# Layer norm, recurrent attention branch and a four-layer decoder on one core: the branch's input handling and block structure rearranged

**Profiler page.** How to read it: one execution, slowest core, us unless ns; L and a number is a source line. 1 busy time by engine, 2 the same in 40 slices (tenths; PEclk the granted TensorE clock), 3 DMA queues, 4 the chain that set the end, 5 groups by cost and what they waited for, 6 DMA issues and landing times. The chain is left out here.

```text
span 3597.8 us, 52228 instructions
## 1 busy us (share of the span) xinstructions
PE 3028.2 (84%) x17704; PEld 1653.9 (46%) x17704; DVE 2295.9 (64%) x4622; ACT 1613.4 (45%) x2148; POOL 1619.0 (45%) x1670
## 2 busy tenths in 40 slices
PE   5776775889997978989988969899979689999898
PEld 2213212444444854444447834444448544444387
DVE  5336335777785547787765557868845577777654
ACT  3683783545453224455442235454532254554421
POOL 0000004768764017677661046676730176786510
PEclk9897897999998989999998979999989899999989
DMA  1000003001000011001000020010000110110001
GB/s 37 2 6 18 2 7 95 19 15 31 16 13 1 19 45 31 15 22 31 7 7 10 10 65 19 17 30 16 10 1 18 54 25 14 27 25 10 4 14 29
DMA packets 73345, 75.14 MB, mean 21 GB/s; under 512 B 16352, under 2 KB 50272, under 8 KB 73056
## 3 DMA queue, kind: packets, MB, share of 16 engines
q1 hardware_dynamic: 73056, 71.53, 7.8%
HBM read 24.81 MB, written 3.15 MB: 8 GB/s over the span
## 5 line engine op out<-in xcount | busy, mean ns | idle before, releaser
L669 ACT ACTIVATE probs<-banks 128x1024 f32<-128x1024 f32 (+1 forms) x512 | 496.6, 970 | 495.5 <-PE banks L824 486.7
L557 POOL TENSOR_TENSOR prob_sum<-prob_sum,probs 128x512 f32<-128x512 f32 (+3 forms) x640 | 677.6, 1059 | 26.3 <-POOL prob_sum L557 16.1
L502 DVE TENSOR_TENSOR prob_sum<-prob_sum,probs 128x512 f32<-128x512 f32 (+3 forms) x640 | 571.6, 894 | 76.6 <-POOL probs L545 40.6
L814 PE MATMUL banks<-query_room,key_room 64*128 64x512 f32 (+2 forms) x4608 | 582.1, 367 | 35.5 <-DMA shift<-maxrow 18.7
L844 PE MATMUL banks<-probs,values 128*64 128x512 f32 (+3 forms) x2560 | 497.4, 484 | 3.3 <-POOL probs L545 3.3
L814 PEld LDWEIGHTS banks<-query_room,key_room 64*128 64x128 f32 x4608 | 370.6, 189 | 260.8 <-issue 138.8
L1032 PE MATMUL banks<-key_room,query_room 128*128 128x512 f32 x1536 | 401.2, 412 | 17.1 <-DVE key_room L910 13.6
L476 DVE TENSOR_REDUCE earlier<-banks 128x1 f32<-128x512 f32 x512 | 328.2, 681 | 114.4 <-PE banks L755 112.8
L755 PE MATMUL banks<-key_room,query_room 64*128 64x512 f32 (+3 forms) x1536 | 319.6, 413 | 75.2 <-ACT query_room L604 28.8
L533 POOL TENSOR_TENSOR swapped<-swapped,sin 128x512 f32<-128x512 f32 x160 | 223.5, 1397 | 315.5 <-DMA swapped<-raw 315.5
L564 POOL TENSOR_TENSOR mixed<-mixed,recip 128x512 f32<-128x512 f32 x128 | 171.4, 1339 | 426.3 <-ACT recip L629 426.3
(11 more groups left out here) (179 smaller groups left out, 3909.6 us busy)
## 6 DMA issues: line engine op xcount, KB each, us to landing
swapped<-raw SPq DMA_DIRECT2D x640, 64.0 KB, 2.0
wgu<-in_wg_dram SPq DMA_DIRECT2D x32, 128.0 KB, 2.6
wgu<-in_wu_dram SPq DMA_DIRECT2D x32, 128.0 KB, 2.8
wd<-in_wd_dram SPq DMA_DIRECT2D x32, 128.0 KB, 3.1
shift<-maxrow SPq DMA_DIRECT2D x256, 2.0 KB
wq<-in_wq_pairs_dram SPq DMA_DIRECT2D x4, 512.0 KB, 3.5
wo<-in_wo_pairs_dram SPq DMA_DIRECT2D x4, 512.0 KB, 5.9
total<-in_x_dram SPq DMA_DIRECT2D x2, 512.0 KB, 4.2
```

Of the source, the lines that this page charges most:

```text
L502: dve.tensor_tensor(to, to, m.probs[s % PROBS][:, 0, column:column + HALF - q0], ALU.add).then_inc(m.s_add_v, 1)
L557: pool.tensor_tensor(to, to, m.probs[s % PROBS][:, 1, column:column + HALF - q0], ALU.add).then_inc(m.s_add_p, 1)
L669: act.activation(to[:, :, q0:HALF], scores[:, :].rearrange("p (k q) -> p k q", k=2)[:, :, q0:HALF], ACT.Exp, scale=1.0 / math.sqrt(HD)).th ...
L814: pe.matmul(scores[:, i * HALF + column:i * HALF + column + HALF - q0], stationary[rows, gp, t % 4 * P:(t % 4 + 1) * P], moving[rows, q0:H ...
```

**Starting point.**

| | us |
|---|---|
| median of 3 runs | 3602.8 |
| lowest and highest | 3594.08, 3604.77 |
| the profiled execution, its own time | 3599.52 |
| span of its core in the profile | 3597.8 |
| pass over the first batch, from its input's load to that of the second | 19.4 to 282.1 |
| decoder and end, from the load of the normalized input | 545.4 to 3597.8 |

**Task.**

```python
# x: (2, 1024, 128) fp32
xn = layernorm(x)
return x + attn(xn) + ffn(xn)

def attn(x):                       # 16 heads of 8
    sq, sk, sv = (lin(x, W, b) for the three)
    g = exp(-softplus(lin(x, Wg, bg)))
    M = g_t * M + k_t v_t^T        # a scan over the 1024 positions
    Hseq = q_t M
    Q, K = l2norm(lin(Hseq, Wq, bq)), l2norm(lin(Hseq, Wk, bk));  V = lin(x, Wv, bv)
    return lin(softmax(Q K^T * softplus(temp)) V, Wo, bo)

def ffn(x):                        # 4 layers
    x = clip(x + causal_attention(rms(x)))    # 16 heads of 64, rotary
    x = clip(x + mixture_of_8_experts(rms(x)))
```

**Modification.**

- One start block takes the place of the blocks for constants, branch weights, first input and decoder start. It issues the load of the first batch's input first, then seven loads that it waits for ("early"), then eight that it doesn't wait for ("late": other weights, the second batch's input, the rotary tables); the heads block waits for the late ones. It also normalizes the first batch and sets the decoder's constants.
- The second batch is normalized inside the full attention of the first: statistics on VectorE after its first chunk, the root on ScalarE at its exponential 24, the normalization after the second chunk.
- The normalized input stays on chip and the decoder reads it there; it is no longer stored and loaded.
- The branch's sum is stored in the full attention's last step without a wait; the decoder waits for it only where it first reuses the place (fifth head pair of its attention). Two semaphores outlive the blocks for this and are cleared at the end.
- The loop over the two batches becomes two copies of its instructions. Several buffers move into the decoder's `mixed` room.

```diff
+LATE = 8
...
+TOTAL_SLOT = 4
...
-def first_constants(nc, m, d):
...
-def decoder_start_block(nc, m, d):
-
-    with nc.Block() as block:
-        @block.sync
-        def _(sp):
-            for b in range(BATCH):
-                sp.dma_start(m.x[:, b, :, :], m.normed[b].rearrange("(t p) c -> p t c", p=P)).then_inc(m.s_load, 16)
-            sp.dma_start(m.cos[:, :], d["cos"]).then_inc(m.s_load, 16)
-            sp.dma_start(m.sin[:, :], d["sin"]).then_inc(m.s_load, 16)
-            sp.wait_ge(m.s_load, 16 * (BATCH + 2))
-
...
             def take(h):
...
+                if h == TOTAL_SLOT:
+                    act.wait_ge(m.s_sums, BATCH * 16)
...
+def lasting_tensors(m):
+    m.ident = m.sb("ident", [P, P])
+    m.eps = m.sb("eps", [P, 1])
+    m.shift_rows_of = [m.sb(f"shift{i}", [P, HALF], F32R) for i in range(SHIFTS)]
+    m.shift_one = m.sb("shift_one", [P, P], F32R)
+    m.ones = m.sb("ones", [P, HD])
+    m.cos, m.sin, m.causal = (m.sb(n, [P, w]) for n, w in (("cos", T), ("sin", T), ("causal", HALF)))
+    m.expert_no = m.sb("expert_no", [P, BATCH * TT, EXPERTS])
+    m.x = m.sb("x", [P, BATCH, TT, C])
+    m.mixed_room = m.sb("mixed", [P, MIXED * HALF])
+    m.total = [m.mixed_room[:, (TOTAL_SLOT + 2 * b) * HALF:(TOTAL_SLOT + 2 * b + 2) * HALF].rearrange("p (t c) -> p t c", c=C)
+               for b in range(BATCH)]
...
+    m.square = m.mixed_room[:, 0:2 * HALF].rearrange("p (t c) -> p t c", c=C)
+    m.bn, m.moments = m.sb("bn", [P, TT, 6]), m.sb("moments", [P, TT, 4])
+    m.widen_loaded = m.mixed_room[:, 8 * HALF:12 * HALF].rearrange("p (k n) -> p k n", n=P)
...
-def branch_weights_block(nc, m, d):
...
+def start_block(nc, m, d):
     with nc.Block() as block:
         @block.sync
         def _(sp):
-            loads = ((m.w_twice[:, :, :], d["w_twice"].rearrange("k c n -> c k n")), (m.b_twice[:, :], d["b_twice"]),
+            sp.dma_start(m.total[0], d["x"][0].rearrange("(t p) c -> p t c", p=P)).then_inc(m.s_load, 16)
+            early = ((m.w_twice[:, :, :], d["w_twice"].rearrange("k c n -> c k n")), (m.b_twice[:, :], d["b_twice"]),
                      (m.widen_loaded[:, :, :], d["widen"].rearrange("j p n -> p j n")),
-                     (m.sum_rows[:, :, :], d["sum_rows"].rearrange("j p n -> p j n")), (m.same_head[:, :], d["same_head"]),
-                     (m.stacker[:, :, :], d["stacker"].rearrange("g p n -> p g n")), (m.splits[:, :], d["splits"]),
-                     (m.w_turned[:, :, :], d["w_turned"].rearrange("k c n -> c k n")), (m.b_col[:, :], d["b_col"]),
-                     (m.b_row[:, :, :], d["b_row"].unsqueeze(0).broadcast_to([P, 2, C])), (m.temps[:, 0:1], d["temp_col"]),
-                     (m.temps[:, 1:1 + AH], d["temp_row"].unsqueeze(0).broadcast_to([P, AH])))
-            for to, source in loads:
-                sp.dma_start(to, source).then_inc(m.s_load, 16)
-            sp.wait_ge(m.s_load, 16 * len(loads))
+                     (m.temps[:, 0:1], d["temp_col"]), (m.temps[:, 1:1 + AH], d["temp_row"].unsqueeze(0).broadcast_to([P, AH])),
+                     (m.splits[:, :], d["splits"]), (m.sum_rows[:, :, :], d["sum_rows"].rearrange("j p n -> p j n")))
+            for to, source in early:
+                sp.dma_start(to, source).then_inc(m.s_load_wo, 16)
+            late = ((m.same_head[:, :], d["same_head"]), (m.stacker[:, :, :], d["stacker"].rearrange("g p n -> p g n")),
+                    (m.w_turned[:, :, :], d["w_turned"].rearrange("k c n -> c k n")), (m.b_col[:, :], d["b_col"]),
+                    (m.b_row[:, :, :], d["b_row"].unsqueeze(0).broadcast_to([P, 2, C])),
+                    (m.total[1], d["x"][1].rearrange("(t p) c -> p t c", p=P)), (m.cos[:, :], d["cos"]), (m.sin[:, :], d["sin"]))
+            for to, source in late:
+                sp.dma_start(to, source).then_inc(m.s_late, 16)
+            sp.wait_ge(m.s_load_wo, 16 * len(early))
+        @block.gpsimd
+        def _(pool):
+            pool.memset(m.ident[:, :], 0.0).then_inc(m.s_set, 1)
+            pool.memset(m.causal[:, :], 0.0).then_inc(m.s_set, 1)
+            pool.wait_ge(m.s_set, 2)
+            pool.affine_select(out=m.ident[:, :], in_=m.ident[:, :], compare_op=ALU.not_equal, fill=1.0, base=0,
+                               pattern=[[-1, P]], channel_multiplier=1).then_inc(m.s_set, 1)
+            pool.affine_select(out=m.causal[:, HALF - P:HALF], in_=m.causal[:, HALF - P:HALF], compare_op=ALU.is_ge, fill=FAR, base=0,
+                               pattern=[[-1, P]], channel_multiplier=1).then_inc(m.s_set, 1)
+            for e in range(EXPERTS):
+                pool.memset(m.expert_no[:, :, e:e + 1], float(e)).then_inc(m.s_set, 1)
+            pool.wait_ge(m.s_set, 4 + EXPERTS)
         @block.vector
         def _(dve):
-            dve.wait_ge(m.s_load, 16 * 12)
+            dve.memset(m.eps[:, :], EPS).then_inc(m.s_ones, 1)
+            dve.memset(m.ones[:, :], 1.0).then_inc(m.s_ones, 1)
+            for shift in m.shift_rows_of:
+                dve.memset(shift[:, :].bitcast(F32), 0.0).then_inc(m.s_ones, 1)
+            dve.memset(m.shift_one[:, :].bitcast(F32), 0.0).then_inc(m.s_ones, 1)
+            dve.wait_ge(m.s_ones, 3 + SHIFTS)
+            for i in range(2):
+                dve.memset(m.shift_one[HD * i:HD * i + 1, :].bitcast(F32), 1.0).then_inc(m.s_ones, 1)
+            dve.wait_ge(m.s_ones, 5 + SHIFTS)
+            dve.wait_ge(m.s_load, 16)
+            input_statistics(dve, m, 0)
+            input_normal(dve, m, 0)
+            dve.wait_ge(m.s_load_wo, 16 * 7)
             dve.tensor_scalar(m.b_twice[:, GATES:GATES + 1], m.b_twice[:, GATES:GATES + 1], -1.0, None, ALU.mult).then_inc(m.s_norm_v, 1)
             dve.tensor_copy(m.widen[:, :, :], m.widen_loaded[:, :, :]).then_inc(m.s_norm_v, 1)
-            dve.wait_ge(m.s_norm_v, 2)
+            dve.wait_ge(m.s_norm_v, 2 * TT + 4)
+        @block.scalar
+        def _(act):
+            act.preload_act_table_set("natural_log_exp_and_others")
+            act.wait_ge(m.s_ones, 1)
+            input_root(act, m)
     m.clear_semaphores()
+def input_statistics(dve, m, b):
+    for tt in range(TT):
+        dve.bn_stats(m.bn[:, tt, :], m.total[b][:, tt, :]).then_inc(m.s_norm_v, 1)
+    dve.wait_ge(m.s_norm_v, TT)
+    for tt in range(TT):
+        dve.bn_aggr(m.moments[:, tt, 0:2], m.bn[:, tt, :]).then_inc(m.s_norm_v, 1)
+    dve.wait_ge(m.s_norm_v, 2 * TT)
+    dve.tensor_tensor(m.square[:, :, :], m.total[b], m.moments[:, :, 0:1].broadcast_to([P, TT, C]), ALU.subtract).then_inc(m.s_norm_v, 1)
+def input_normal(dve, m, b):
+    dve.wait_ge(m.s_norm_a, 2)
+    dve.wait_ge(m.s_norm_v, 2 * TT + 1)
+    dve.tensor_tensor(m.x[:, b, :, :], m.square[:, :, :], m.moments[:, :, 2:3].broadcast_to([P, TT, C]),
+                      ALU.mult).then_inc(m.s_norm_v, 1)
+    dve.wait_ge(m.s_norm_v, 2 * TT + 2)
+def input_root(act, m):
+    act.wait_ge(m.s_norm_v, 2 * TT)
+    act.activation(m.moments[:, :, 3:4], m.moments[:, :, 1:2], ACT.Ln, bias=m.eps[:, 0:1]).then_inc(m.s_norm_a, 1)
+    act.wait_ge(m.s_norm_a, 1)
+    act.activation(m.moments[:, :, 2:3], m.moments[:, :, 3:4], ACT.Exp, scale=-0.5).then_inc(m.s_norm_a, 1)
...
-    m.gates = m.sb("gates", [P, T])
+    m.gates = m.mixed_room[:, 2 * HALF:4 * HALF]
+    free = [m.mixed_room[:, i * HALF:(i + 1) * HALF] for i in range(8, 12)]
...
-    m.outer = [m.sb(f"outer{i}", [P, HALF]) for i in range(2)]
-    m.read = [m.sb(f"read{i}", [P, HALF]) for i in range(2)]
+    m.outer, m.read = free[0:2], free[2:4]
...
+            pe.wait_ge(m.s_late, LATE * 16)
...
-def full_attention_block(nc, m):
+def full_attention_block(nc, m, b):
...
-            dve.tensor_tensor(m.total[:, :, :], m.total[:, :, :], m.b_row[:, 1, :].unsqueeze(1).broadcast_to([P, TT, C]),
+            dve.tensor_tensor(m.total[b], m.total[b], m.b_row[:, 1, :].unsqueeze(1).broadcast_to([P, TT, C]),
                               ALU.add).then_inc(m.s_sum, 1)
             for ch in range(chunks):
                 store(ch)
+                if ch == 0 and b + 1 < BATCH:
+                    input_statistics(dve, m, b + 1)
+                if ch == 1 and b + 1 < BATCH:
+                    input_normal(dve, m, b + 1)
             dve.wait_ge(m.s_sum, 1)
             dve.wait_ge(m.s_wo, 1)
-            dve.tensor_tensor(m.total[:, :, :], m.pair_bank[0][:, :].rearrange("p (t c) -> p t c", c=C), m.total[:, :, :],
+            dve.tensor_tensor(m.total[b], m.pair_bank[0][:, :].rearrange("p (t c) -> p t c", c=C), m.total[b],
                               ALU.add).then_inc(m.s_sum, 1)
             dve.wait_ge(m.s_sum, 2)
 
...
+            sp.wait_ge(m.s_sum, 2)
+            sp.dma_start(m.sums[b].rearrange("(t p) c -> p t c", p=P), m.total[b]).then_inc(m.s_sums, 16)
...
+                if s == 24 and b + 1 < BATCH:
+                    input_root(act, m)
...
-def input_block(nc, m, d, b):
...
-def leave_block(nc, m, b):
-    with nc.Block() as block:
-        @block.sync
-        def _(sp):
```

(87 more changed lines are left out.)

**After the run.** The edit saved 0.99% of the run time.

The kernel after takes 3566.31 us (3555.18 to 3568.17) against 3600.68 us for the kernel before in the same comparison: a ratio of 0.9901, with a 95% interval of 0.9886 to 0.9917. That is 34 us or 1.0% faster, inside the range that was forecast. The two profiles differ by the same amount: spans of 3597.8 and 3563.2 us.

The account below looks back on a forecast made before the run. The prediction took a chain of transfers and block ends to set the time in three stretches where engines mostly idle. Its terms, 11 + 17 + 16 - 3 = 41 us saved, gave 3561 us, range 3550 to 3571.

Parts of the forecast that it names:

- these three places: Kernel start, between the passes, decoder's entry: waits shrink, saving about 11, 17 and 16 us.
- The first: Kernel start: the 12.8 us from last branch constant to first transpose shrink to some 2.2 us, saving about 11 us.
- the landing of the last constant: Kernel start: the last branch constant was assumed to land at 16.95 us, unchanged.
- The stall that did not come: First full attention: ScalarE waits 1 to 2 us for VectorE's statistics, as exponential 24 comes at about 163 us.
- the moved work: First full attention: activations 0.5 us, stall 1 to 2 us; clearing two semaphores about 1 us; 3 us subtracted in total.
- Its rival for the other side: Decoder: second copy and moved buffers slow its 3,000 us by some 1.5%, giving 3615 us; held unlikely, slower given 0.02.

**Why the prediction was right, and which of its terms were not.**

**The main cause: three chains of waits at the edges of the branch became shorter.** From one profile to the other the time outside the decoder fell from 567.1 to 516.9 us; over all eight traces it was 561.5 to 567.1 us in the five of kernels with the old branch and 515.1 to 517.6 us in the three with the new one. At the start the first transpose came at 14.87 instead of 29.76 us, since the input was loaded and normalized while the constants arrived. Between the passes the gap from the sum to the next transpose fell from 18.68 to 1.28 us, and at the decoder's entry from 17.80 to 1.68 us: two stores, their landing, the loads, a normalization and the ends of the blocks in between left the chain, because the data stayed on chip, the store of the sum was no longer waited for, and the second batch was normalized while ScalarE was busy with exponentials of the first. The three gaps are alike in all of these traces: 28.5 to 29.8, 16.9 to 19.3 and 16.7 to 17.8 us in the five, 14.8 to 14.9, 1.3 and 1.7 us in the three. No run undid one of these steps alone, so how much each of them gives within a gap is not shown.

**The terms of the sum.** The prediction put 11, 17 and 16 us for these three places; 14.9, 17.4 and 16.1 were measured. The first was too small in one step: it left the landing of the last constant at 16.95 us, and it came at 12.62, because the first issue moved from 2.42 to 0.81 us and because five of the twelve constants, which nothing needed yet, were issued behind it. The last one that the wait covers was issued at 7.67 us instead of 13.16; it then took 4.95 us to land instead of 3.79, with the DMA engines' share in the start stretch at 0.91 instead of 0.41. Behind the landing 2.25 us were left, where 2.2 had been reckoned.

**The stall that did not come.** The prediction let ScalarE wait 1 to 2 us for the statistics of the second batch, with exponential 24 (counted from 0) at about 163 us, which takes the exponentials from the start of the first one, at 139.75 us, at 0.92 us each. But behind the fourth and the sixth they wait for TensorE, 0.92 and 0.66 us. The profile before shows it:

```profile
139.75 3.77 ACT L1500 ACTIVATE weights<-banks 128x1024 f32<-128x1024 f32 x4 [2.78 <-PE banks L1511]
144.44 1.94 ACT L1500 ACTIVATE weights<-banks 128x1024 f32<-128x1024 f32 x2 [0.92 <-PE banks L1511]
147.04 13.86 ACT L1500 ACTIVATE weights<-banks 128x1024 f32<-128x1024 f32 x15 [0.66 <-PE banks L1511]
```

So exponential 24 ends 24.8 us behind the start of the first, in both profiles, and not 23; after the change it ended at 146.85 us and the statistics at 146.87. The attention grew by 0.55 us, the root's two activations of 0.31 and 0.22 us. With the 0.8 us at the kernel's end the moved work cost 1.3 us instead of 3. The first pass ahead of its attention was 2.8 us shorter, which the prediction did not have; part of that is scatter, since this stretch took 108.0 to 110.1 us in the five traces with the old branch and 107.2 to 108.4 us in the three with the new one.

**The decoder, which the prediction left where it was, gave 15.6 us back in this pair of profiles.** Its instructions are the same, but its four attentions took 2410 us instead of 2395, and TensorE was busy for 13.3 us more. In each layer, some 196 us in, a GpSimd addition and a VectorE addition start within 25 ns of each other. In the profile before VectorE came first in all four layers, in that after GpSimd. With GpSimd first VectorE is held for 1.1 us and TensorE starts that much later. Over the next 64 us TensorE's granted clock was 0.89 in three layers and 0.95 in one, where it had been 0.97 in three and 0.89 in one. Over all eight traces the 15 layers with VectorE first took 599.2 us of attention on average, the 17 with GpSimd first 603.3 us: 4.1 us a layer, 17 us in four. Winning the tie is not enough, though. From the tie to the end of the attention, 8 of the 15 took 400.6 to 400.9 us, at a clock of 0.97; the other 7 took 404.2 to 406.5 us, at 0.89 to 0.92 and without the hold; the 17 took 404.6 to 407.4 us. What lowered the clock in the 7 stays open; one of them is the first layer of the profile before.

That this is a cause and not a sign was tried by turning the tie with one small memset. On GpSimd, it took the kernel before from 3610.1 to 3597.2 us (ratio 0.9962, 0.9949 to 0.9976), and the kernel after to 3551.5 us. On VectorE, it put GpSimd first in all layers and took the kernel before from 3608.3 to 3612.6 us (ratio 1.0013, 1.0000 to 1.0026, which is hardly clear of 1). Some 17 us lie between the two, as the layers say. In the traces the memset by itself gains nothing: with VectorE first in all layers the decoder of the kernel before took 3030.7 us without it and 3032.1 with it. In the kernel after its gain shows in the traces alone (decoder 3033.2 us instead of 3046.3 and 3047.8): the ratio to the kernel before was 0.9852 (0.9831 to 0.9873) with it on one chip and 0.9853 (0.9837 to 0.9870) without it on another. With the tie given to VectorE in both kernels their decoders took 3032.1 and 3033.2 us: the change does nothing else to the decoder that these traces show.

The Trainium skill, in "SBUF — State Buffer", section "Who interferes with whom", says that a VectorE instruction with two SBUF inputs contends with a GpSimd instruction that reads SBUF, and that the issue order decides which of the two blocks. The traces agree on the contention (0.68 us or 1.81 for VectorE, 1.28 or 1.85 for GpSimd). On the order they do so only from some lead on: GpSimd, recorded 14 or 15 ns ahead in the profile before, was the one that was held.

**Its rival for the other side.** The prediction named the second copy and the moved buffers as what could slow the decoder, by 1.5% through its granted clock, and gave 3615 us for it; 1.5% of 3,000 us is 45 us, which gives 3606. Two copies alone did nothing (1.0004, 0.9992 to 1.0015). The new addresses alone cost 0.17% (0.06 to 0.29), 4 to 6 us, with GpSimd first in three of four layers. Whether addresses shift the odds of the tie is not settled: at the same addresses layers fell both ways, and in both profiles of the unchanged kernel after GpSimd was first in eight of eight.

**How large the change is.** The first comparison gave 34 us; in a later one it was 51 us (ratio 0.9853, 0.9837 to 0.9870), near the 50 us outside the decoder. The kernel after ran four times in each, and the two intervals (0.9886 to 0.9917 in the first) lie apart. The difference fits the tie: the kernel before took 3600.7 us in the first comparison and 3608 to 3610 us in later ones, and its one profile, of 3597.8 us, had every tie in its favour. That its other executions lost ties more often is inferred from the two memsets and was not traced, and a difference between chips is not ruled out. So the forecast of 3561 us was near in part by luck: the gains were 9 us larger than reckoned and the decoder was 15.6 us slower, and the two misses have opposite signs.

**What to carry to other kernels.**

Where a stage ends in store, wait, load and the next begins with a short computation, read the gap from the last useful operation to the next one in the timeline: nearly all of it goes when the data stays on chip and the computation moves into a stage where its engine idles. When a change should not touch a later stage and that stage still moves by half a per cent, align the two traces instruction by instruction and look for the first place where an order flips; turn that place alone before blaming the change. One profile of each kernel can carry such a flip in every iteration, so compare the stretch that was changed and the untouched rest separately.

**What the hardware showed that was not expected.**

- A few nanoseconds decide a tie of 1.1 us. GpSimd's addition was always recorded first where no memset had been put in. With a lead of 3 to 17 ns VectorE still got through and GpSimd took 1.83 to 1.85 us; with a lead of 16 to 50 ns GpSimd ran in 1.27 to 1.29 us and VectorE took 1.78 to 1.81. The lead changed from layer to layer with the GpSimd multiplication ahead of it, which took 1281 to 1302 ns on the same shape. Why it varies stays open.
- The granted clock costs more than the delay ahead of it. Over the 64 us behind the tie it was 0.97 in 8 of the 15 layers with VectorE first and 0.89 to 0.92 in the other 7, and 0.89 in 16 of the 17 with GpSimd first. Where the order of two additions holds VectorE for 1.1 us, the layer is 4.1 us longer on average; most of that goes with the clock behind it and not with the delay itself. From the tie to the end of the attention, layers with VectorE first took 400.7 us on average at 0.97 and 405.2 at 0.89 to 0.92, those with GpSimd first 407.0 at 0.89.
